# The value products of the first attention, issued in turns over four groups of result rows

**Profiler page.** The page is one execution under the profiler, slowest core; times in us unless marked ns, Lnnn a source line. Parts: engine busy times, 40 slices in busy tenths (PEclk is TensorE's granted clock), DMA queues, the critical chain, the costliest instruction groups (busy, mean ns, idle before and its releaser), DMA issues. The chain is left out here.

```text
span 2868.1 us, 54499 instructions
## 1 busy us (share of the span) xinstructions
PE 2369.9 (83%) x15993; PEld 1392.6 (49%) x15993; DVE 1762.3 (61%) x4403; ACT 1007.3 (35%) x1757; POOL 1319.4 (46%) x1823
## 2 busy tenths in 40 slices
PE   3585999999899993678958889999969969999667
PEld 1253444343444431455736665444426647777435
DVE  5896666676666664544556664333238768888551
ACT  2232444444444441223412222222223335555322
POOL 3546888888888872000011112344425644444331
PEclk9796999999999996798979999999978989999879
DMA  1251111111111115100012002536202234444330
GB/s 65 63 120 36 40 47 39 47 43 43 44 41 47 39 39 164 51 0 15 0 71 56 1 1 56 104 65 107 55 13 68 84 109 149 152 152 149 123 106 29
DMA packets 117293, 188.80 MB, mean 66 GB/s; under 512 B 13571, under 2 KB 41274, under 8 KB 116694
## 3 DMA queue, kind: packets, MB, share of 16 engines
q1 hardware_dynamic: 110590, 177.00, 21.8%
q10 hardware_dynamic: 6624, 10.82, 1.3%
HBM read 131.04 MB, written 56.74 MB: 65 GB/s over the span
## 5 line engine op out<-in xcount | busy, mean ns | idle before, releaser
L797 POOL TENSOR_SCALAR one_hot<-places,slot 128x256 bf16<-128x256 f32 x512 | 460.8, 920 | 13.4 <-POOL slot L794 13.4
L885 DVE CUSTOM_DVE_ANT_0 masked_scores<-banks,band_mask 128x384 bf16<-128x384 f32 (+1 forms) x512 | 253.9, 523 | 193.9 <-PE banks L992 148.8
L1733 DVE SCALAR_TENSOR_TENSOR hidden<-banks,m_b,gelu 128x512 f32<-128x512 f32 x120 | 90.1, 751 | 218.4 <-ACT gelu L1774 218.4
L1774 ACT ACTIVATE gelu<-banks,m_b 128x512 f32<-128x512 f32 x136 | 93.4, 687 | 262.5 <-PE banks L1790 262.5
L3102 ACT ACTIVATE p_windowed<-banks 128x512 f32<-128x512 f32 (+1 forms) x256 | 145.8, 570 | 98.8 <-PE banks L3172 81.5
L1049 PE MATMUL banks<-p_local,v_banded 128*32 128x384 f32 (+2 forms) x1280 | 176.5, 405 | 0.0
L3026 POOL TENSOR_SCALAR_AFFINE_SELECT p_windowed<-p_windowed 128x512 f32<-128x512 f32 x128 | 81.2, 635 | 204.5 <-ACT p_windowed L3102 204.5
L992 PE MATMUL banks<-k_stack,q_stack 72*128 72x384 bf16 (+1 forms) x512 | 143.9, 322 | 26.1 <-DVE q_stack L903 26.1
L890 DVE TENSOR_REDUCE maxima<-banks 128x2 f32<-128x512 f32 x256 | 158.7, 682 | 0.3 <-PE banks L999 0.2
L940 ACT ACTIVATE p_local<-banks 128x768 f32<-128x768 f32 x128 | 96.9, 808 | 164.0 <-PE banks L1032 164.0
L1719 POOL TENSOR_TENSOR hidden_gated<-hidden,m_gates_by_unit 128x512 f32<-128x512 f32 x60 | 75.8, 1264 | 152.7 <-DVE hidden L1733 147.4
(11 more groups left out here) (453 smaller groups left out, 5668.3 us busy)
## 6 DMA issues: line engine op xcount, KB each, us to landing
head_sums<-sums SPq DMA_DIRECT2D x128, 256.0 KB, 2.0
q_stack<-q_parts SPq DMA_DIRECT2D x128, 144.0 KB
k_stack<-k_parts SPq DMA_DIRECT2D x128, 144.0 KB
m_gates_by_unit<-turned_gates SPq DMA_DIRECT2D x4, 3840.0 KB, 25.5
gates_by_unit<-turned_gates SPq DMA_DIRECT2D x4, 3840.0 KB, 25.6
value_sums<-head_sums SPq DMA_DIRECT2D x40, 256.0 KB, 4.6
inverses<-inverse_denominators ACTq DMA_DIRECT2D x40, 256.0 KB, 4.9
q_linear<-q_parts SPq DMA_DIRECT2D x64, 144.0 KB
```

The lines of the kernel that those rows point to most:

```text
L797: ins = pool.tensor_scalar(hot[u][:, t], places[:], slot8[:, t:t + 1], None, ALU.is_equal)
L885: v.tensor_tensor_reduce(out=seen[:, t, lo:hi], in0=query_ps(G_LOC[t])[:, lo:hi], in1=mask[:, lo:hi], scale=1.0, scalar=LOW, op0=ALU.add, ...
```

**Starting point.**

| | us |
|---|---|
| median of 3 runs | 2873.22 (2872.66 to 2874.01) |
| the profiled execution, its own time | 2869.81 |
| its span | 2868.1 |
| PE busy over the span | 2369.9 (83%) |
| POOL busy | 1319.4 (46%) |
| DVE busy | 1762.3 (61%) |
| ACT busy | 1007.3 (35%) |
| one-hot rows on POOL (L797), x512 | 460.8 |
| value products (L1049) with p_local, x1280 | 176.5 |
| value products (L1049) with p_top, x512 | 122.7 |

**Reference program.**

```python
band = jnp.abs(idx[:, None] - idx[None, :]) <= WINDOW
attn = jnp.where(band[None, None], attn, -jnp.inf)
local_out = jnp.einsum('bhnm,bhmd->bhnd', jax.nn.softmax(attn, axis=-1), v)
...
top_idx = jax.lax.top_k(scores, k_tokens)[1]
...
attn_t = jnp.einsum('bhnd,bhkd->bhnk', q, k_t) * scale
topk_out = jnp.einsum('bhnk,bhkd->bhnd', jax.nn.softmax(attn_t, axis=-1), v_t)
k_g, v_g = (k[:, :, :N_GLOBAL], v[:, :, :N_GLOBAL])
...
out = (local_out + topk_out + global_out) / 3.0
```

**Patch.** The order of the value tiles in the two lists changes; (SEL, 2, 0), the global tile, moves from the early list to the late one, and (LOC, 2, 0) and (LOC, 6, 1) from the late list to the early one. So the early list has 8 tiles instead of 7, and the late one 7 instead of 8. The flag that makes a product start a group's sum instead of adding to it is now set for the first four tiles of the early list. The set of products is the same.

```diff
     LOC, SEL = (0, QR), (2 * QR, 3 * QR)
-    EARLY = [(SEL, 0, 0), (SEL, 0, 1), (SEL, 1, 0), (SEL, 1, 1), (SEL, 2, 0), (LOC, 5, 1), (LOC, 1, 0)]
-    LATE = [(LOC, 2, 0), (LOC, 6, 1), (LOC, 0, 0), (LOC, 4, 1), (LOC, 3, 0), (LOC, 7, 1), (LOC, 4, 0), (LOC, 3, 1)]
+    EARLY = [(SEL, 0, 0), (SEL, 0, 1), (LOC, 1, 0), (LOC, 5, 1), (SEL, 1, 0), (SEL, 1, 1), (LOC, 2, 0), (LOC, 6, 1)]
+    LATE = [(SEL, 2, 0), (LOC, 0, 0), (LOC, 4, 1), (LOC, 3, 0), (LOC, 7, 1), (LOC, 4, 0), (LOC, 3, 1)]
...
-                        start = first and (i < 2 or rows == LOC)
+                        start = first and i < len(LOC + SEL)
```

**Forecast.** The early stretch and DVE's chain behind it bound a head, then POOL at about 12.0 to 12.1 us. 61 x 0.80 = 49 us, plus 1.5 us at the last head, gave 2823 us, 8 in 10 between 2814 and 2846.

**Outcome.** Run time went down by 1.1%.

The kernel takes 2839.18 us (median of 5 runs, 2836.45 to 2849.22) where it took 2873.22; the ratio is 0.989, with a 95% interval of 0.9867 to 0.9912. That is 34 us less. The profiled execution took 2836.45 us, with a span of 2834.8 us.

What follows compares the result with a forecast made beforehand.

Steps and rivals of the forecast that it cites:

- The main cause: Early stretch of value products: its deepest group falls from three tiles to two, 2.75 to 1.9 us, 0.85 us less.
- The gain of a head: First attention: DVE, idle 2.08 us behind the early stretch, moves ahead by 0.85 us; 0.80 us taken off a head.
- POOL would want 12.0 to 12.1 us: POOL's round of one head: 84% busy, its own round about 12.0 to 12.1 us, TensorE's about 12.0.
- the two waits it named: POOL's idle time spent waiting for others: 0.62 us before the band cut, 0.29 us before the value copies.
- the one on the late stretch: Late stretch shrinks from 1.92 to about 1.25 us; TensorE already waits 0.23 us for DVE's maxima, so worth nothing.
- the 1.5 us that the forecast gave to the end of the heads: At the last head of the first attention: 1.5 us gained, beside 49 us from 61 heads.
- The other side: Only two groups run at once: early stretch 3.2 us, 0.45 us more on 64 heads, 2902 us; slower 0.04.

Runs made afterwards that it cites:

- the early half alone: Against the kernel before, only the global tile (SEL, 2, 0) moves from the early list to the late one; 2828.9 us against 2875.09, ratio 0.9839.

**Why the prediction was right, and where it was 16 us short.**

It forecast 2823 us (2814 to 2846) and the kernel took 2839.18: the right side, within the range, and a gain of 34 us where 50 were forecast.

The gain comes from one tile. The product with the global keys has left the early stretch, the first of the two stretches of value products in TensorE's round of one head (a pair of head and batch). That stretch became 0.86 us shorter, and a round 0.85 us. Issuing the tiles in turns over the four groups of result rows, the other part of the new order, adds nothing to it. Part of the gain was lost again because TensorE's clock fell in some heads, behind a wait that moving two banded tiles out of the late stretch had made longer.

- **The main cause held.** The prediction said that the early stretch lasts as long as its deepest group of result rows. Before, three 512-wide tiles stood on one group; after, two at most. The forecast was 0.85 us off the stretch; up to the start of the next query group it went from 2.70 to 1.84 us. With the global tile alone moved to the late list, and no turns over four groups, the stretch was 1.84 us and the kernel took 2828.9 us instead of 2875.09. With the turns alone it stayed at 2.70 us and the heads at 12.87, and the kernel took 2871.28. With two more banded tiles in the early stretch and the global one still there, it stayed at 2.70 us as well: it is the depth that counts and not the number of tiles.
- **The gain of a head reached the time.** The forecast was 0.80 us off each head, because DVE, which reduces the next scores to maxima, stood idle just behind the early stretch. DVE's idle time there fell from 2.08 to 1.23 us and a head of the steady loop went from 12.87 to 12.025 us. The forecast that POOL would want 12.0 to 12.1 us for its own work on a head, and so about meet TensorE, held too: it starts the band cut every 12.03 us. Its working did not quite give that, as 12.84 less the two waits it named, 0.62 and 0.29 us, is 11.93. A pause of 0.43 us before the copy of the global keys, which it left in, has become 0.52.
- **The step that failed** is the one on the late stretch, which said of its gain: "that gain turns into waiting and is worth nothing". The first part was right, the stretch fell from 1.92 to 1.28 us and the wait for the maxima grew from 0.23 to 0.79 or 0.87 us. But this wait has a price. Just behind it TensorE's granted clock fell from 1.00 to 0.50 for 6.8 us (513.73 to 520.56), in three heads of the steady loop, at 2.8 us each. In the last two heads it fell twice more, for 3.4 us each, and instead of the 1.5 us that the forecast gave to the end of the heads they lost 2.1; with the global tile alone moved, they gained 1.4. It had never fallen in the heads of before. With the late stretch alone shortened the kernel took 2898.61 us instead of 2875.09, with six heads of 15.85 us. With the whole change kept and the wait filled by products with zero weights it took 2825.84 us, without a fall in the heads: within 3 us of the forecast and 13 us less than the change itself (the two did not run side by side; against the kernel before, which ran beside each, the ratios are 0.984 and 0.989 or 0.990).
- **Nor was that gain worth nothing in itself.** Heads at the full clock take 12.025 us with the whole change, and 12.18 with the global tile alone moved or with the wait filled: 0.15 us a head, about 9 us over the heads, which the falls of the clock (8.5 us, and the end of the heads) took back. The forecast had neither of the two terms; that it came so near owes something to this.
- **The books of the traced execution.** 61 heads at 0.845 us make 51.5; the three falls take back 8.5; the last two heads, with the two shorter falls, lose 2.1; the first starts 0.9 us earlier: 41.9 us at the end of the heads (the parts are rounded). Another 8.6 us went in the stages behind them, which took 1780.9 us where they took 1772.3 before. But a second trace of the same kernel took 1771.5 us there, and the other kernels 1770.7 to 1780.3. It is a spread from run to run, which was not explained further.
- **Open.** The two traced executions of the changed kernel are the fastest of their runs. Others that took 2849 to 2852 us had a mean granted clock of 0.909 instead of 0.915 to 0.918; more falls would explain them, but no trace shows it. Why three or six of some sixty like waits let the clock fall, and the others not, was not settled either.
- **The other side** was to be 2902 us, if only two groups could run at once. The first passes of the four groups start within 0.01 us of each other (906.26 and 906.27), and the 384-wide ones take 0.84 us for two in a row as they took 0.83 before: that case did not arise.

**What to carry to other kernels.**

Count for each group of result rows how many passes stand on it between two waits. Here the stretch lasted as long as the deepest group, and moving one tile of that group to another stretch was worth its whole length (0.85 us), since the engine that waited for what follows had been idle for longer than that. Shorten a stretch only where what follows can start sooner: where TensorE would only wait longer for another engine, work may be better left there, or even put there: in this kernel waits of 0.79 to 0.88 us were at times followed by a halved clock, and waits of up to 0.61 us in the same place never were. And compare the cadence of single heads, not only sums: a few heads of 14.85 us among sixty of 12.02 show at once what an average hides.

**What the hardware showed beside that.**

The value products do not start in the order in which they are issued. In the kernel before, the banded tiles stand behind the global one in the list, yet start at 905.40 us and the global one at 906.24; in the kernel with the global tile moved, they stand behind four selected tiles and start 0.02 us after the first. So a pass on one group of result rows can start ahead of one that was issued before it on another. That has a limit which was not looked into: in the kernel before, with five tiles ahead of them, the banded tiles start 0.89 us after the first selected one, though their groups are free. "TensorEngine Tiling (Array Packing)" of the Trainium skill says in its key properties that tiles operate independently, and the traces agree in that passes on four groups overlap (906.26 and 906.27 us).

With the early stretch shortened, every second head took 12.4 us instead of 12.0 where the late list kept all its banded tiles or was filled up. DVE's second write of the maxima is longer there. The timeline of DVE in the kernel with the early half alone, two heads in turn:

```profile
708.87 0.28 DVE L900 SCALAR_TENSOR_TENSOR max_rows<-maxima,max_rows 128x24 bf16<-128x24 f32 x1
...
720.85 0.65 DVE L900 SCALAR_TENSOR_TENSOR max_rows<-maxima,max_rows 128x24 bf16<-128x24 f32 x1
```

And the timeline of POOL in the same kernel:

```profile
707.93 1.09 POOL L824 TENSOR_SCALAR_AFFINE_SELECT p_local<-p_local 128x1024 f32<-128x1024 f32 x1
709.32 0.25 POOL L809 COPY v_banded<-values 128x72 f32 x1 [0.30 <-PE banks L1049]
...
720.29 1.09 POOL L824 TENSOR_SCALAR_AFFINE_SELECT p_local<-p_local 128x1024 f32<-128x1024 f32 x1
```

The DVE instruction reads two tiles of SBUF and ends 0.13 and 0.12 us after POOL's band cut (709.15 against 709.02, 721.50 against 721.38), whether it began 0.15 or 0.53 us before that. POOL, which now has no slack, had lost 0.30 us to the late end of the sums in the head before. "SBUF — State Buffer" of the Trainium skill says that a DVE operation with two SBUF inputs and a GpSimd operation that reads SBUF lock a shared pair of ports against each other for a whole instruction; these numbers agree, but no run here took POOL's cut away to show it. In the kernels before and after, this write ends 0.11 to 0.13 us behind the cut as well, in every head but the first, and takes 0.27 to 0.31 us in nearly all. So the wait for DVE's maxima, of which this document speaks, ends in every such head just behind a cut of POOL's. With the whole change the sums end early enough for POOL, which waits for none of them, and a head takes 12.02 us; that this is the reason for the 0.15 us a head is read from these rows and was not tested by itself.
